# Causal-mask products moved ahead of other TensorE work in a fused attention and expert-choice FFN kernel

**Trace summary.** How to read it: one execution, slowest core, us unless ns; L and a number is a source line. 1 busy time by engine, 2 the same in 40 slices (tenths; PEclk the granted TensorE clock), 3 DMA queues, 4 the chain that set the end, 5 groups by cost and what they waited for, 6 DMA issues and landing times.

```text
span 53.2 us, 1112 instructions; the slowest of 8 cores (52.1 to 53.2 us)
## 1 busy us (share of the span) xinstructions
PE 44.7 (84%) x386; PEld 33.8 (64%) x388; DVE 34.9 (66%) x110; ACT 32.6 (61%) x111; POOL 11.3 (21%) x40
## 2 busy tenths in 40 slices
PE   0004699999999999989994999999999999999920
PEld 0002587725987695789923999785326489989910
DVE  0016868543899999998989999669775207340630
ACT  4500529756997999896999385997255760460200
POOL 4604878878874000000000000000000000000000
PEclk9999999999999999999999999999999999999999
DMA  0567999900001799999899999950000000000011
GB/s 0 126 91 200 320 271 274 373 31 0 0 6 49 145 139 188 403 320 305 259 348 265 302 320 366 360 206 3 0 0 0 0 0 0 12 0 0 0 44 55
DMA packets 3189, 7.69 MB, mean 145 GB/s; under 512 B 360, under 2 KB 1008, under 8 KB 3184
## 3 DMA queue, kind: packets, MB, share of 16 engines
q1 hardware_dynamic: 3184, 7.62, 48.5%
HBM read 7.48 MB, written 0.14 MB: 143 GB/s over the span
## 4 chain that ended last, share of the span: by engine, by line
PE 77%; ACT 8%; DMA 6%; DVE 2%; issue 2%
PE bank L398 11%; PE bank L429 7%; PE bank L441 7%; PE bank L342 7%; DMA xs_in<-xs 6%; PE bank L347 5%; PE bank L358 5%; PE bank L338 5%; PE bank L372 4%; PE bank L435 4%; ACT ex L620 4%; PE bank L363 4%; PE bank L352 3%; PE bank L381 2%; PE bank L392 2%; ACT kT L599 2%
## 5 line engine op out<-in xcount | busy, mean ns | idle before, releaser
L769 DVE SCALAR_TENSOR_TENSOR ahead<-probs_row,probs,tie 128x256 bf16<-128x256 f32 x16 | 6.7, 478 | 0.0
L398 PE MATMUL bank<-vS,AT 128*128 128x128 f32 x48 | 6.2, 279 | 0.0
L398 PEld LDWEIGHTS bank<-vS,AT 128*128 128x128 f32 x48 | 5.7, 192 | 0.1
L748 DVE TENSOR_TENSOR qk<-bank,rn 128x512 f32<-128x512 f32 x8 | 5.0, 682 | 0.0
L744 DVE TENSOR_REDUCE ssq<-sq 128x4 f32<-128x512 f32 x5 | 3.3, 682 | 2.3 <-ACT sq L589 2.3
L620 ACT ACTIVATE ex<-bank,neg_max 128x64 f32<-128x64 f32 x16 | 4.3, 369 | 0.4 <-DVE neg_max L774 0.4
L454 PE MATMUL bank<-ident,xc 128*128 128x128 f32 x1 | 0.5, 472 | 4.7 <-DVE xc L809 4.7
L358 PE MATMUL bank<-ident,qk 128*128 128x128 f32 x32 | 4.4, 274 | 0.0
L358 PEld LDWEIGHTS bank<-ident,qk 128*128 128x128 f32 x32 | 3.7, 141 | 0.8 <-DVE qk L748 0.5
L429 PE MATMUL bank<-w_in,picked 128*64 128x512 f32 x16 | 4.1, 611 | 0.0
L363 PE MATMUL bank<-wvo,xT 128*128 128x512 f32 x8 | 4.0, 606 | 0.0
(11 more groups left out here) (173 smaller groups left out, 98.3 us busy)
## 6 DMA issues: line engine op xcount, KB each, us to landing
w_in<-w SPq DMA_DIRECT2D x8, 512.0 KB, 12.3
probs_row<-probs_dram SPq DMA_DIRECT2D x2, 512.0 KB, 6.8
wqk_in<-wk_T SPq DMA_DIRECT2D x2, 256.0 KB, 4.9
wv_in<-wv SPq DMA_DIRECT2D x2, 256.0 KB, 6.6
wo_in<-wo_T SPq DMA_DIRECT2D x2, 256.0 KB, 6.6
wqk_in<-wq_T SPq DMA_DIRECT2D x2, 128.0 KB, 3.6
wqk_in<-wq_T SPq DMA_DIRECT2D x1, 256.0 KB, 5.0
xs_in<-xs SPq DMA_DIRECT2D x1, 140.5 KB, 3.0
```

The source lines that it names most:

```text
L398: mm = pe.matmul(OB[dst], AT[:, g, h, blk, :], vS[:, src, g * G + h, :], start=(first and h == 0), stop=(last and h == G - 1))
L748: return dve.tensor_tensor(qk[:, g, t, w, :].rearrange("p (h d) -> p h d", h=G), PJ[g][t][name][:, :].rearrange("p (h d) -> p h d", h=G), ...
L769: return dve.scalar_tensor_tensor(out=ahead[:, t, e, :], in0=probs_row[:, e, :], scalar=probs[:, t, e:e + 1], in1=tie[:, t, :], op0=ALU.su ...
```

**Starting point.**

| what | value |
|---|---|
| time, median of 3 | 55.44 us (55.09 to 55.76) |
| span of the profiled execution, slowest core | 53.2 us (cores: 52.1 to 53.2) |
| TensorE products busy | 44.7 us, 84% |
| VectorE busy | 34.9 us, 66% |
| ScalarE busy | 32.6 us, 61% |
| TensorE clock granted | 0.998 to 1.000 on all cores |
| TensorE's share of the chain that ended last | 77% |

**Task.**

```python
xn = layernorm(x)                                   # x: (8, 256, 128) float32
# chunked attention, 8 heads of 128, chunks of C = 64 rows
q = rms_norm(xn @ Wq.T) * gain;  k = rms_norm(xn @ Wk.T);  v = xn @ Wv.T
scores = where(tril, q @ k.T / sqrt(128), -inf)     # inside each chunk
y_in   = softmax(scores) @ v
state  = state * gamma[n] + k.T @ v                 # from chunk to chunk
y_cross = q @ state_before_this_chunk
attn = (y_in + y_cross) @ Wo.T
# expert choice, 8 experts, each takes its top 64 rows
g, m = top_k(softmax(xn @ gate_w).T, 64)
ffn = scatter_add(m, g * (gelu(xn[m] @ w1[e]) @ w2[e]))
return x + attn + ffn
```

**Modification.** The mask product leaves the function of the diagonal scores and becomes a step of its own. For group 0 it is issued before the ends instead of after them. For group 1 it is issued ahead of the wait for the copy of the last query unit, behind a wait for the copy of the tile-0 keys, which read the same bank. The products, operands and banks are the same. TensorE has two steps more in its list.

```diff
+            def mask(g):
+                return pe.matmul(DB[g][:, :], ident_b[:, :], causal_b[:, :, :].rearrange("p j s -> p (j s)"), start=True,
+                                 stop=False, skip_group_check=True)
+
             def diag(g):
-                pe.matmul(DB[g][:, :], ident_b[:, :], causal_b[:, :, :].rearrange("p j s -> p (j s)"), start=True,
-                          stop=False, skip_group_check=True)
                 for h in range(G):
...
             pe.wait_ge(act_step, act_at["c01q"])
+            done("mask0", mask(0))
             done("ends0", ends(0))
             done("diag0", diag(0))
...
             pe.wait_ge(act_step, act_at["cV10"])
             done("V00", values_in(0, 0))
+            pe.wait_ge(act_step, act_at["c10k"])
+            done("mask1", mask(1))
             pe.wait_ge(act_step, act_at["c11q"])
             done("diag1", diag(1))
             pe.wait_ge(dve_step, dve_at["attn0"])
```

**Forecast.** TensorE was taken as the bound, with one hole waiting for ScalarE's copy of group 1's last query unit. Group 1's 0.3 us less 0.05 us gave a 0.25 us gain, group 0 nothing: 55.44 - 0.25 = 55.2 us, range 54.75 to 55.65.

**Outcome.** Change in run time: -1.2%.

The changed kernel takes 54.4 us, the median of 4 runs (54.16 to 54.55). Against the kernel before, the ratio is 0.9875 (0.9828 to 0.9922); of 55.44 us that is 0.69 us less. The two medians, of three and of four runs, lie further apart, 1.04 us; the text goes by the ratio and its interval. Timed again, the ratio was 0.9857 (0.9796 to 0.9917). All comparisons here leave out slow executions, those with one die at a lower clock or over 1.5% above the fastest of the same kernel.

The account below looks back on a forecast made before the run.

Parts of the forecast that it names:

- Group 1: Mask product ahead of the wait: its 0.32 us fit into 0.42 us of TensorE idle; diagonal products start 0.3 us earlier.
- the 0.05 us taken off: Group 1's diagonal products: deduction from the 0.3 us because their first weight load has no product to hide behind.
- Group 0: Mask and ends only change places; diagonal 0 and its maxima keep their times, the ends finish 0.32 us later.
- ScalarE: Group 0's ends: ScalarE takes them some 0.15 us later, absorbed by 0.41 us of idle before the key copy.
- the feared push of the last query copy: Strongest way to slower: later ends push ScalarE's copies and exponentials, so the last query copy, by 0.32 us; 55.7 us.
- The rest of the way: After the wait, TensorE alone from 28.92 to 50.91 us, apart from 0.02 us; the gain arrives nearly whole.
- Likeliest time and chances: Whole kernel: 55.2 us; chances 0.2 for faster by over 1%, 0.73 within 1%, 0.07 slower by over 1%.

**Why the prediction was right in group 1, wrong in group 0, and too small.**

The main cause of the 0.69 us (ratio 0.9875, 0.9828 to 0.9922) is two gains of like size on TensorE, 0.59 us together, both carried to the end. Group 1's mask product left the path between a wait and the diagonal products, 0.33 us. Group 0's mask no longer stands between two blocks of half-width products, which takes out two changes of TensorE between full and half-width weights, 0.26 us. From the turn ahead of group 0's ends to the last group of products all cores took 27.46 or 27.47 us before and 26.88 or 26.89 us after, 1.05% of 55.44 us.

**Group 1: mechanism right, size too small.** The prediction held that the mask fits into TensorE's idle time while it waits for ScalarE's copy of the last query unit. It does: from the start of the value products to the first diagonal product it was 2.63 us, and 2.30 us with this move alone. (The "four value products" of the prediction are two, with two records each; nothing hangs on that.) The term that was mis-sized is the 0.05 us taken off because the first weight load of the diagonal products "has no product to hide behind". It cost nothing that can be seen: the first diagonal product now starts 4.56 us after the start of the turn behind group 0's diagonal products (27.48 - 22.92, core 0), where the mask product started 4.57 us after it before (28.14 - 23.57). The 0.33 us hold more than the mask itself: two half-width mask products, run side by side with no change of width around them, took 0.21 us. So by estimate some 0.1 us, 0.32 - 0.21, was the change from the full-width mask to the half-width diagonal products, which now falls into the idle time too; no run tried this in group 1.

**Group 0: the step that failed.** The prediction said that "the mask and the ends only change places between fixed neighbours; diagonal 0 starts and ends as before". It priced each block by its time before and took the sum as independent of the order. With that move alone the stretch from the turn ahead to the turn behind went from 2.55 to 2.29 or 2.30 us on every core. The diagonal products started 1.26 us after the turn ahead, in place of 1.47 us. That it is the width and not the place of the mask was shown by leaving the mask behind the ends and making it with two half-width products: again 2.29 or 2.30 us, and with group 1's move added the kernel ran at 0.9855 beside 0.9857 for the full change on the same chip. The reverse holds as well: alternating full-width cross products and half-width ends added two changes and no product, and 0.35 us (ratio 1.0067, 1.0021 to 1.0113).

The sign was in the trace before, though not the price: counting the changes in the column of weight shapes, from the turn ahead of the ends to the turn behind the diagonal products, would have shown four before and two after. The Trainium skill, "TensorEngine Tiling (Array Packing)", section "Key Properties", says that a change of tiling mode, "not just tile", drains TensorE, and that different tiles can work in parallel. The traces agree that a change costs time, 0.26 us for two at the mask and 0.35 us for two among the cross products, and that tiles work in parallel, 0.21 us for two half-width mask products side by side. What TensorE does during a change no trace shows.

**ScalarE: right.** The prediction had ScalarE take the ends of group 0 some 0.15 us later, and the 0.41 us of idle time ahead of a key copy absorb it. Counted from the turn ahead of them, the ends start 0.22 us later on core 0, not the 0.32 us of the mask's old price, and ScalarE takes them 0.12 us later. The idle time took that up, and also the 0.26 us by which the key turn came earlier, and none of it is left. The copy starts 0.70 us after the turn that feeds it both before and after, so the feared push of the last query copy never came.

**The rest of the way: right.** Behind the diagonal products of group 1 the chain is TensorE alone, 21.99 us in both traces.

**Likeliest time and chances: wrong.** 55.2 us and 0.73 for within 1% came from a gain of 0.25 us. The traces give 0.59 us, just over 1% by itself, and the measured median of 54.4 us lies under the range of 54.75 to 55.65 us; by the ratio, 0.9875 of 55.44 us is 54.75 us, its very edge. No term of the prediction leads to that edge; that it is met is luck. What the ratio shows beyond 1.05% isn't the change as far as any trace shows: the rest of the span lies ahead of this stretch, and its start varied between 20.01 and 21.23 us over the eight cores of one execution. Why the ratios of both full kernels lie under, and those of the single moves above, what their traces make stays open. The scatter of the last core could do it: as means over all cores the full change gave 0.63 us, with a standard error of 0.07 us, the two single moves 0.29 and 0.26 us.

**What to carry to other kernels.**

When TensorE products of full and half-width weights are mixed, put those of one width together, and count the changes of width before and after a reordering: here each pair of changes was worth 0.26 to 0.35 us, as much as hiding a whole 512-column product. A product that opens a bank and needs only constants belongs ahead of the wait that its followers need, provided that the bank is free. With a gain under 1% and a start that scatters by a microsecond, compare a stretch on all cores, and the mean of all cores' spans, beside the time of the slowest.

**What the runs showed of the hardware that was not expected.**

- The same products in another order took 2.29 us in place of 2.55 us, with all operands, banks and neighbours equal, at a mean granted clock of 0.997 to 1.000 on all cores.
- Two mask products of 64 columns of weights and 512 streamed columns each, to the two halves of one bank's partitions, held TensorE for 0.21 us together. The full-width product for the same values held it for 22.49 - 22.17 = 0.32 us ahead of half-width neighbours.
- Changes of width didn't all cost the same: two more among the cross products cost 0.35 us, two fewer around the mask gave 0.26 us.
